# Turning x_hat by block transfers and VectorE instead of TensorE, in a fused attention and feed-forward kernel

### What is the reference?

```python
def attn(x):                       # gated attention in groups of 32 tokens, plus a linear part
    normed = layernorm(x) * g + b
    v, gate = split(silu(normed @ W_h + b_h))      # 256 + 256
    qk = silu(normed @ W_qk + b_qk)                # 128
    quad_q, lin_q, quad_k, lin_k = heads(qk)
    a = relu(quad_q @ quad_k.T / 32 + rel_bias) ** 2      # within groups of 32
    o = a @ v + lin_q @ (lin_k.T @ v) / n                 # n = 256
    return (gate * o) @ W_out + b_out + x
def ffn(x):                        # ternary weights with scales
    h = silu(x @ w1) * (x @ w2)    # 128 -> 512
    h = gelu(gelu(h @ h1) @ h2)    # 512 -> 512 -> 512
    return h @ w3                  # 512 -> 128
x = x + layernorm(attn(layernorm(x)))
x = x + layernorm(ffn(layernorm(x)))
```

### What does the change do?

In the loop TensorE no longer transposes x_hat of the next chunk. SyncE issues 16 transfers that place the 32 by 32 blocks of x_hat at their transposed places in x_swap (each run is 32 numbers, 128 bytes); VectorE transposes inside all blocks in one instruction, into x_turn; ScalarE rounds that to xt_hi, now after all four blocks of the first hidden layer's GELUs, and VectorE takes xt_lo after the statistics of x1. The gate's first products stand after three of the four blocks of the second hidden layer instead of ahead of it, and the first two blocks of a hidden layer are taken half by half.

```diff
+            def swap_blocks(i):
+                sp.wait_ge(x_hat_set, i + 1)
+                for b in range(P // GROUP):
+                    s = slice(b * GROUP, (b + 1) * GROUP)
+                    for c in range(P // GROUP):
+                        r = slice(c * GROUP, (c + 1) * GROUP)
+                        sp.dma_start(x_swap[r, :, s], x_hat[s, :, r]).then_inc(x_swapped, 16)
...
             with sp.Fori(1, CHUNKS - 2) as i:
                 load_residual(i)
+                swap_blocks(i + 1)
                 load_x(i + 2)
                 store(i - 1)
             load_residual(CHUNKS - 2)
+            swap_blocks(CHUNKS - 1)
             store(CHUNKS - 3)
...
                 if early:
-                    for k in range(KF - 1):
-                        pe.wait_ge(hi_set, KF * f + k + 1)
-                        pe.wait_ge(lo_set, KF * f + k + 1)
-                        product(early[0], k)
-                    for m in early[1:]:
-                        for k in range(KF - 1):
-                            product(m, k)
+                    for ks in (range(KF // 2), range(KF // 2, KF - 1)):
+                        for m in early:
+                            for k in ks:
+                                if m == early[0]:
+                                    pe.wait_ge(hi_set, KF * f + k + 1)
+                                    pe.wait_ge(lo_set, KF * f + k + 1)
+                                product(m, k)
...
                     project_out(i)
-                    first_hidden_layer(f, with_lo, WHOLE, range(2))
-                    if ahead:
-                        turn_x_hat(i + 1)
-                    first_hidden_layer(f, with_lo, WHOLE, range(2, KF))
+                    first_hidden_layer(f, with_lo, WHOLE)
+                    second_hidden_layer(f, with_lo, WHOLE, range(KF - 1))
                     if ahead:
                         pe.wait_ge(xt_hi_set, i + 2)
                         pe.wait_ge(xt_lo_set, i + 2)
                         project_gate(i + 1, [0])
-                    second_hidden_layer(f, with_lo, WHOLE, range(KF - 1))
...
+            def round_x_turn(i):
+                act.wait_ge(x_turned, i - 1)
+                act.copy(xt_hi[:, :], x_turn[:, :]).then_inc(xt_hi_set, 1)
...
                 silu_w1(i - 1)
-                gelus(i - 1, h1_ps, C_SH1, g1_hi, g1_hi_set, blocks=range(2))
+                gelus(i - 1, h1_ps, C_SH1, g1_hi, g1_hi_set)
                 if ahead:
-                    round_x_hat(i + 1)
-                gelus(i - 1, h1_ps, C_SH1, g1_hi, g1_hi_set, blocks=range(2, KF))
+                    round_x_turn(i + 1)
                 gelus(i - 1, h2_ps, C_SH2, g2_hi, g2_hi_set, blocks=range(KF - 1))
...
+            def turn_blocks(i):
+                dve.wait_ge(x_swapped, 16 * (P // GROUP) ** 2 * (i - 1))
+                dve.transpose(x_turn[:, :], flat(x_swap)).then_inc(x_turned, 1)
+
+            def low_x_turn(i):
+                dve.wait_ge(xt_hi_set, i + 1)
+                dve.tensor_tensor(xt_lo[:, :], x_turn[:, :], xt_hi[:, :].bitcast(F32),
+                                  ALU.subtract).then_inc(xt_lo_set, 1)
...
                 low_gelu1(f, 0)
                 low_gelu1(f, 1)
-                if ahead:
-                    low_x_hat(i + 1)
                 y_normalize(i)
                 low_gelu1(f, 2)
                 add_x(i)
                 low_gelu1(f, 3)
+                if ahead:
+                    turn_blocks(i + 1)
                 x1_statistics(i)
                 if ahead:
+                    low_x_turn(i + 1)
                     x_normalize(i + 1)
```

More of the change, by code:

```diff
@@ L125, in build @@
         x_hat = sb("x_hat", [P, TILES, DIM])
+        x_swap = sb("x_swap", [P, TILES, DIM])
+        x_turn = sb("x_turn", [P, CHUNK])
         xt_hi = sb("xt_hi", [P, CHUNK], F32R)
@@ L210, in build @@
         x_normed, x_hat_set, norm_b_set = sem("x_normed"), sem("x_hat_set"), sem("norm_b_set")
+        x_swapped, x_turned = sem("x_swapped"), sem("x_turned")
         xt_ps, xt_hi_set, xt_lo_set = sem("xt_ps"), sem("xt_hi_set"), sem("xt_lo_set")
```

### What does the profiler show before the change?

One profiled execution on the slowest core, in us unless ns is written; L12 is line 12 of the kernel. 1 busy time (PEld: TensorE's weight loads), 2 busy tenths in 40 slices (PEclk: granted clock), 3 DMA queues, 4 the chain that ended last, 5 costly groups with the idle time before them and its releaser, 6 DMA issues.

```text
span 302.5 us, 5001 instructions
## 1 busy us (share of the span) xinstructions
PE 288.4 (95%) x1567; PEld 241.0 (80%) x1567; DVE 233.3 (77%) x677; ACT 176.5 (58%) x290; POOL 119.4 (39%) x160
## 2 busy tenths in 40 slices
PE   6999798999999999999999999999999999999990
PEld 2688676889887898879888888889887888777990
DVE  4476768976888698976888698976888678758854
ACT  1276824766455835766455834776455834686980
POOL 1444336134733256134743255134733244113702
PEclk9999999999999999999999999999999999999997
DMA  5919100010200001010200001010200011000011
GB/s 149 381 56 362 56 0 2 1 37 2 69 0 7 28 15 55 0 35 0 69 0 16 19 28 42 0 35 0 69 0 0 0 41 28 2 0 0 2 35 40
DMA packets 14848, 12.71 MB, mean 42 GB/s; under 512 B 978, under 2 KB 13140, under 8 KB 14836
## 3 DMA queue, kind: packets, MB, share of 16 engines
q1 hardware_dynamic: 13600, 9.45, 10.1%
q0 software_dynamic: 992, 2.90, 2.9%
q10 hardware_dynamic: 244, 0.20, 0.2%
HBM read 10.44 MB, written 2.10 MB: 41 GB/s over the span
## 4 chain that ended last, share of the span: by engine, by line
PE 87%; DVE 6%; POOL 2%; issue 2%; ACT 2%; DVEq 0%; POOLq 0%
PE bank L410 25%; PE bank L411 25%; PE bank L383 9%; PE bank L393 4%; PE bank L356 2%; PE bank L365 2%; PE bank L369 2%; PE bank L479 2%; PE bank L473 1%; PE bank L401 1%; PE bank L486 1%; PE bank L348 1%; PE bank L315 1%; PE bank L349 1%; PE bank L350 1%
## 5 line engine op out<-in xcount | busy, mean ns | idle before, releaser
L659 ACT ACTIVATE gelu_t<-bank,vec 128x512 f32<-128x512 f32 (+1 forms) x72 | 47.2, 656 | 52.7 <-PE bank L411 52.4
L410 PE MATMUL bank<-h_hi,ffn_hi 128*128 128x512 f32 (+1 forms) x180 | 66.2, 377 | 0.5 <-DVE h_lo L876 0.5
L411 PE MATMUL bank<-h_lo,ffn_hi 128*128 128x512 f32 (+1 forms) x180 | 64.9, 369 | 0.0
L410 PE MATMUL bank<-g_hi,ffn_hi 128*128 128x512 f32 (+1 forms) x144 | 52.0, 371 | 0.0
L411 PE MATMUL bank<-g_lo,ffn_hi 128*128 128x512 f32 (+1 forms) x144 | 51.7, 368 | 0.0
L651 ACT ACTIVATE silu_h<-bank,vec 128x512 f32<-128x512 f32 (+1 forms) x36 | 23.0, 641 | 29.0 <-PE bank L411 29.0
L410 PEld LDWEIGHTS bank<-h_hi,ffn_hi 128*128 128x128 f32 x180 | 33.8, 188 | 7.2 <-issue 1.0
L411 PEld LDWEIGHTS bank<-h_lo,ffn_hi 128*128 128x128 f32 x180 | 33.8, 188 | 5.1
L890 DVE TENSOR_TENSOR h_lo<-gelu_t,h_hi 128x512 fp32r<-128x512 f32 (+1 forms) x36 | 26.7, 759 | 12.8 <-ACT h_hi L661 12.7
L1088 POOL TENSOR_SCALAR h_hi<-silu_h 128x512 fp32r<-128x512 f32 (+1 forms) x36 | 26.1, 725 | 22.0 <-DVE silu_h L870 22.0
L410 PEld LDWEIGHTS bank<-g_hi,ffn_hi 128*128 128x128 f32 x144 | 27.0, 188 | 5.3 <-issue 0.2
(11 more groups left out here) (125 smaller groups left out, 568.3 us busy)
## 6 DMA issues: line engine op xcount, KB each, us to landing
ffn<-in_ffn_w SPq DMA_DIRECT2D x5, 512.0 KB, 9.0
ffn_hi<-in_ffn_w POOLq DMA_DIRECT2D x5, 512.0 KB, 5.6
x_res<-in_x SPq DMA_DIRECT2D x8, 256.0 KB, 2.9
x_in<-in_x SPq DMA_DIRECT2D x7, 256.0 KB, 2.9
out_x<-y_out SPq DMA_DIRECT2D x7, 256.0 KB, 2.4
att<-in_att_w SPq DMA_DIRECT2D x1, 320.0 KB, 4.3
ffn<-in_ffn_w SPq DMA_DIRECT2D x1, 256.0 KB, 9.2
ffn_hi<-in_ffn_w POOLq DMA_DIRECT2D x1, 256.0 KB, 8.6
```

The costliest lines, as they stand in the source:

```text
L410: pe.matmul(ps, ffn_hi[:, w], hi, start=start, stop=False)
L411: return pe.matmul(ps, ffn_hi[:, w], lo, start=False, stop=stop)
L659: act.activation(gelu_t[:, m, s], bank[b0 + m][:, s], ACT.Gelu, scale=col(scale + m))
```

### What were the times without the change?

| | |
|---|---|
| time, median of 3 runs | 303.33 us (302.69 to 304.88) |
| profiled execution: its own time / span of its trace | 304.39 us / 302.5 us |
| granted TensorE clock, mean | 0.995 |
| TensorE busy (matmul) | 288.4 us, 95% |
| VectorE busy | 233.3 us, 77% |
| ScalarE busy | 176.5 us, 58% |
| GpSimd busy | 119.4 us, 39% |
| chain that ended last | TensorE 87%, VectorE 6% |
| the 16 DMA engines | 14848 packets, 12.71 MB, mean 42 GB/s |

### What was expected?

TensorE was taken to bound the loop: 1.8 us stall less 0.6 saved is 1.2 net per iteration, raised to 1.5 for short transfers, 9 us over six. Predicted 312.3 us, between 304.5 and 324.

### What happened to the run time?

Slower: a run takes 11.3% more time than it did.

The changed kernel takes 338.87 us (median of 4 runs, 338.17 to 342.52) against 304.11 us for the kernel before (302.69 to 306.40): ratio 1.113, 95% interval 1.108 to 1.119. It is slower by 35 us. The prediction was slower as well, but 312.3 us, at most 324.

A forecast was written before the change was run, and what follows sets the result against it.

The forecast's parts named there:

- What bounds the loop: TensorE, busy 95% of the span and 87% of the chain of waits; late xt_lo stalls it some 1.8 us per iteration.
- The issue time: On the one queue after x_hat, 16 transfers start 0.43 us apart, the last at 161.4 us.
- The landing: Each transfer lands about 2.4 us after its issue, the last block at about 163.8 us.
- slower short transfers: Transfers of 128-byte runs may issue or land later than full ones; likeliest net loss put at 1.5 us, not 1.2, per iteration.
- TensorE's clock: No term in the prediction; per iteration it counted only TensorE's 1.8 us stall against 0.6 us saved.
- The saving: Four transpositions of x_hat removed from TensorE's path: 0.60 us per iteration, 3.6 us over six.
- The way to the other side: Blocks land by about 162 us, the stall vanishes, only 3.6 us saving remains: 299.7 us; faster by over 1% had chance 0.10.

### Why was the prediction wrong in size, and right in direction?

The main cause of the 35 us is the count of transfers: one queue issues 16 of them one after the other, 0.645 us each, so VectorE can start on x_turn only 11.5 us after x_hat, and TensorE waits about 4.1 us per iteration for xt_lo (24.5 us over six) and then runs 7 to 14 products at half its clock. With four issues for the same bytes and runs, the blocks left in their rows, the kernel took 302.81 us, against 305.23 for the kernel before; with 16 issues for a quarter of the bytes it took 337.69 us in one run.

Point by point:

- *What bounds the loop.* TensorE, said the prediction, and a late xt_lo would stall it after three of four blocks of the second hidden layer, because VectorE meets the transfers in order and the statistics of x1 stand ahead of the low part. The trace shows this chain link by link.
- *The issue time: the step that failed first.* The prediction took 0.43 us per start from a load out of memory at the start of the kernel, 15 x 0.43 = 6.5 us to the last start. The 16 issues within SBUF run 0.645 us apart, 9.7 us. The landing was shorter than assumed (1.8 us, not 2.4). Together VectorE's transposition starts 11.5 us after x_hat and not 8.8, and the wait is about 4.1 us where 1.8 was forecast. The prediction did add 0.3 us per iteration for slower short transfers; 2.3 were wanted, 14 us in all.
- *TensorE's clock: left out.* The sum counted the wait alone and put nothing for the clock. In the trace the granted clock fell after each of the six waits, to 0.76 or 0.88 over 14 us, and 7, 11 or 14 products ran 0.43 us apart and not 0.23; by their starts that is 13.4 us over the six, about as much as the missing wait. With 18 unread products in the place of each wait the clock stayed at full and the kernel took 331.76 us, a ratio to before of 1.087 and not 1.113: with the clock kept up some 8 us of the 35 come back. The Trainium skill, "TensorE: Matmul & The Clock Gate", "Wait — 56ns, not 53.3ns?", has products of 512 columns start 426.7 ns apart at the lower level; the 0.43 us of the trace agree.
- *The saving: too large by a third.* The four transpositions were put at 0.60 us per iteration, 3.6 us in all, by the busy time of their row. What they held up TensorE was 0.45 us: with the transfers left out entirely an iteration shrank from 33.87 to 33.42 us, 2.3 us over the six (202.2 against 204.5), and the kernel took 302.61 us against 305.23. The row's 0.60 overlaps the product behind it.
- *The way to the other side.* That blocks landing early would remove the wait was right: with four issues the time was 0.989 of before. The 299.7 us given for it are 303.33 less the 3.6 us of saving; the measured gain was 2.4 us, from 305.23 to 302.81. That kernel leaves the blocks in their rows; one that puts them at their transposed places early enough was not run.

Per iteration, by the starts of TensorE's products: 4.2 us of wait, plus 2.2 us of slow clock, less 0.4 us, is 6.0 us. The six iterations take 240.9 us against 204.5, 36.4 us more. The spans differ by less, 34.2 us, because the rest of the trace is shorter after, ahead of the loop by 1.7 us (41.66 to its start, 43.40 before) and behind it by 0.4. The way to the loop varies between traces apart from what the loop does: the kernels with no transfers and with four issues, alike at 33.42 and 33.43 us per iteration, reach it after 41.80 and 45.88 us. The filling took 9.5 us out of the six iterations (240.9 to 231.4) and not 13.4, mostly because at full clock another wait appears, 0.57 us per iteration, for the GELUs' low parts that ScalarE and VectorE make late.

### What carries over to other kernels?

Count the issues of a queue as work in a row, at the duration of the same kind of transfer, and not only bytes and landing: here it was 16 x 0.645 us with 16 KB each, and 10.04 us for all 16 with 4 KB each. A wait of TensorE can cost more than its length: behind waits of 4.2 us the products ran at half clock and cost 2.2 us more, so a forecast of such a wait needs a second term. And take the cost of small TensorE work from the starts of its neighbours, since busy times overlap.

### What did the runs show of the hardware?

- A transfer within SBUF took SyncE's queue about 0.60 us to issue with 32 partitions (0.645 from start to start), with 128 or with 32 runs of 128 bytes alike (601 and 590 ns in the median), and 0.63 us with 128 partitions and 512 runs. In the same loop the issue of a 256 KB load or store took 0.37 to 0.42 us. Why those are shorter stays open: no run varied only the place of the data or only the shape of the pattern.
- 2048 runs of 128 bytes within SBUF, given in four issues, had landed before VectorE asked, 6.6 us after the first issue; each of the four landed 2.2 us after its issue in the median, where 256 KB stores took 2.4. The Trainium skill, "DMA: Bandwidth & Descriptors", "Why small descriptors are slow (HBM only)", says that transfers from SBUF to SBUF don't suffer the penalty of short runs; the run with four issues agrees as far as its landing in time tells, as no run moved the same bytes in longer runs.
- VectorE's transposition inside 32 by 32 blocks of 128x512 float32 took 0.70 to 0.71 us, like its other passes of that size (0.69 us for a low part).
